# Edge stages of a graph network: TensorE's columns gathered at Pool's marks, picks spread, factors in PSUM

## The chip, the cores and the metric

One core of a Trainium2 chip runs the whole program. The metric is the device time of one execution in microseconds (us), the median of several. TensorE (PE) multiplies matrices, VectorE (DVE) and ScalarE (ACT) work elementwise, Pool (GpSimd) issues the gathers, and SyncE (SP) issues the other transfers. Each engine works through its own program, written out by hand, and meets the others only at semaphores.

## The reference, cut to what matters

There are 12,500 nodes with 16 features each and 412,500 edges, sorted by target (`dst`). Three convolutions (conv stages) and one maximum (max stage) run over the edges.

```
h = relu(layernorm(x))
for i in 0, 1, 2:                                  # conv stages
    W   = (edge_attr[E, 8] @ edge_w[i] + edge_b[i]).reshape(E, 16, 16)
    msg = einsum('ei,eio->eo', h[src], W)          # h of the edge's source node
    h   = relu(norm(segment_sum(msg, dst) + h @ root_w[i] + root_b[i]))
x = x + (h @ pred_w + pred_b)
h = relu(layernorm(x))
x = x + segment_max(h[src] * edge_weight, dst) @ W.T + b   # max stage
```

A message can be written as a table row times factors: the kernel puts `h @ edge_w` of every node in a DRAM table with 16 x 9 = 144 numbers a node (8 features and the bias), fetches the row of the edge's source, multiplies it by the edge's 8 attributes and sums the 9 terms. In the max stage the row is 16 numbers and the factor a single weight.

## The kernel before

**Tiling.** The edges lie as 128 partitions x 3224 columns, in 124 chunks of T = 26 columns. Buffers are doubled (SLOTS = 2: gathered0 and gathered1, idx0 and idx1, xe0 and xe1, hot_key0 and hot_key1), and a loop's body holds two chunks. The source rows of a chunk's columns come in two ways.

- **Pool** gathers TG = 18 columns, each by one indirect DMA of 128 table rows (L464). It waits for the chunk's index columns (`idx`, copied by VectorE at L854) and for nothing else. It counts what has landed in `got`.
- **TensorE** gathers TP = 8 columns from `h` in SBUF. A *step* (`pe_step`) is eight matmuls of one-hot columns against the two parts of h (L635) and one that masks (L637), into one of four PSUM banks. VectorE *picks* the result (L750: a maximum over 25 blocks, 400 numbers to 16) into `xe`, and a bank is free again after its pick. In the conv stages these 16 numbers must still become 144: TensorE *turns* five and then three picked columns (`pe_turn`, a transpose, L646), ScalarE copies the result to xeT (L708), TensorE makes the *product* with edge_w (`pe_product`, L658), and ScalarE copies the rows into the chunk's `gathered` (L720). The max stage needs no turn and no product.

**VectorE's body of a chunk c** (conv): picks 4 and 5 of chunk c + 1; the wait for `got`; multiplication of Pool's 18 columns by the attributes, in place (L223, `attr` in SBUF); pick 6; the wait for the product rows, multiplication of the 8 columns; pick 7; the sum of nine terms over Pool's columns (*total*, L813); the index columns of chunk c + 2 (L854); total of the 8 columns; pick 0 of chunk c + 2; 16 segment scans (L837), with picks 1, 2 and 3 of chunk c + 2 between and behind them. Max stage: multiplication, pick 6, multiplication, indices, pick 7, then the same.

**TensorE's body of a chunk c1** followed by c2, where HEAD = 4 steps of c2 run ahead:

```
steps 4, 5 of c1 | turn 0 | step 6 | product 0 | step 7
one-hots of c2 awaited | steps 0, 1 of c2 | turn 1 of c1 | steps 2, 3 of c2 | product 1 of c1
```

**ScalarE** builds the one-hots of chunk c + 1 or c + 2 (L511, L516, L527, some ten instructions of 128 x 1024; half of them before the first turn's copy, half after product 0), and does the four copies. **SP** loads keys, masks and attributes of later chunks and stores the scans. Every order above is written out by hand; semaphores carry each completion (`s_gath` of a step, `s_pick` of a pick, `s_xt`, `s_xeT`, `s_prod`, `s_rowsG`, `s_idx`, `s_free`).

Of the kernel before, what the change touches and what calls it, by code (L numbers as in the profile page):

```python
# [11 lines left out]
P = 128  # L12
# [22 lines left out]
HEAD = 4  # L35
# [17 lines left out]
def build(nc, io):  # L53
# [11 lines left out]
    with ctx:  # L65
# [81 lines left out]
        pE = pY[0]  # L147
        pG = [b[:, 0:NEAR * D] for b in (pY[0][:, 2, :], pY[1][:, 0, :], pY[1][:, 1, :], pY[1][:, 2, :])]
# [26 lines left out]
        s_abs = sem("s_abs")  # L175
        s_v = sem("s_v")
# [135 lines left out]
        s_pick.n = BANKS  # L312
        credits("act", "scalar", [s_abs] * 2)
# [137 lines left out]
        def pool_gather(name, table, width, steps, iters, ready):  # L451
# [107 lines left out]
        def edges(name, table, width, attr_dram, attr_width, ready, is_max, v_parts, keyed):  # L559
# [4 lines left out]
                c.n for c in (s_gath, s_pick, s_xt, s_xeT, s_prod, s_rowsG, s_abs))  # L564
            loaded = slots(sem, f"s_attr_{name}")
# [100 lines left out]
            def pe_body(e, c1, c2):  # L666
                for j in range(HEAD, HEAD + 2):
                    pe_step(e, c1, j)
                pe_turn(e, c1, 0)
                for j in range(HEAD + 2, TP - 1):  # L670
                    pe_step(e, c1, j)
                pe_product(e, c1, 0)
                pe_step(e, c1, TP - 1)
                if c2 is not None:
                    pe_hots(e, c2)
                    for j in range(2):
                        pe_step(e, c2, j)
                pe_turn(e, c1, 1)
                if c2 is not None:
                    for j in range(2, HEAD):  # L680
                        pe_step(e, c2, j)
                pe_product(e, c1, 1)
# [3 lines left out]
            def pe(e):  # L686
# [4 lines left out]
                pe_hots(e, first)  # L691
                for j in range(HEAD):
                    pe_step(e, first, j)
                pe_body(e, first, (0, 1))
                with e.Fori(0, iters - 1) as i:
                    pe_body(e, (i, 1), (i + 1, 0))
                    pe_body(e, (i + 1, 0), (i + 1, 1))
                pe_body(e, last, None)
# [25 lines left out]
            def act_body(e, c1, c2, c3):  # L724
                if c2 is not None:
                    hots_end(e, *c2, b_abs)
                act_turn(e, c1, 0)
                act_rows(e, c1, 0)
                if c3 is not None:

                    gate(e, "act", s_gath, number(c1) * TP + (TP + b_gath))
                    hots_begin(e, keyed, *c3, b_abs)
                act_turn(e, c1, 1)
                act_rows(e, c1, 1)

            def act(e):
                act_body(e, (0, 0), None, (1, 0))
                act_body(e, (0, 1), (1, 0), (1, 1))
                with e.Fori(1, iters - 1) as i:
                    act_body(e, (i, 0), (i, 1), (i + 1, 0))  # L740
                    act_body(e, (i, 1), (i + 1, 0), (i + 1, 1))
                act_body(e, (iters - 1, 0), last, None)
                act_body(e, last, None, None)
# [12 lines left out]
            def body(e, c, c1, c2, got):  # L756
# [18 lines left out]
                def head_picks(*js):  # L775
                    for j in js:
                        if c2 is not None:
                            pick(e, c2, j)

                def pool_columns_read():  # L780
                    if c2 is not None:
# [5 lines left out]
                next_picks(4, 5)  # L787

                gate(e, "dve", got[s], i * (16 * TG) + 16 * TG)
                gate(e, "dve", loaded[s], i * 16 + 16)  # L790
                if is_max:
                    by = attr1[s].unsqueeze(2).to_broadcast([P, T, D])
                    m_g = mark(tt(e, msg[:, 0:TG, :], g[:, 0:TG, 0:D], by[:, 0:TG, :], ALU.mult))
                    next_picks(6)
# [6 lines left out]
                    next_picks(7)  # L801
                    need(m_p)
                    all_read()
                    next_picks(8, 9)
                else:

                    def product(a, b):
                        g4 = g[:, a:b, :].rearrange("p t (d f) -> p t d f", f=FB)[:, :, :, 0:EF]
                        return mark(tt(e, g4, g4, attr[s][:, a:b, :].unsqueeze(2).to_broadcast(
# [7 lines left out]
                    next_picks(6)  # L817
# [3 lines left out]
                    next_picks(7)  # L821
                    need(m_g)
                    m_tg = total(0, TG)
                    next_picks(8)
                    need(m_tg)
                    pool_columns_read()
                    need(m_p)
                    m_tp = total(TG, T)
                    next_picks(9)
                    need(m_tp)  # L830
                    all_read()
                head_picks(0)
# [3 lines left out]
                for d in range(D):  # L836
# [13 lines left out]
            got = pool_gather(name, table, width, TG, iters, ready)  # L850
# [6 lines left out]
            def vec(e):  # L857
# [7 lines left out]
                for j in range(HEAD):  # L865
                    pick(e, (0, 1), j)
# [441 lines left out]
```

## Time and profile before

| | |
|---|---|
| Time, median of 3 runs | 16249.88 us (16204.79 to 16320.01) |
| Profiled execution | 16232.47 us, its span 16230.6 us |
| Granted TensorE clock, mean | 0.753 |
| Busy share | Pool 59%, PE 57%, PE weight load 46%, VectorE 42%, ScalarE 32% |
| DMA | 59 GB/s in the mean |

Shares are means over stages: conv stages fill the first three quarters of the span, the max stage the last. In the rows, an instruction stands with its line, its engine, its tile (out<-in) and, in a timeline, its start, its duration, and in brackets the idle time ahead of it on its engine with what ended it; "remote" and "issue" mean that no event in the trace ends that wait. A DMA_INDIRECT on Pool is the issue of one gather.

### The profile page before, as it was taken

How to read it: one execution, taken by the hardware profiler on the slowest of the kernel's cores; microseconds unless marked ns; L12 is line 12 of the kernel's file. 1: busy time of each engine (PE TensorE's matmuls, PEld its weight loads, DVE VectorE, ACT ScalarE, POOL GpSimd, SP SyncE). 2: the span in 40 equal slices, each digit the busy share in tenths (PEclk: the TensorE clock that was granted, in tenths of full speed). 3: DMA queues.
4: the chain of work that ended last, by engine and by line, in shares of the span. 5: the costliest groups of instructions: out<-in, count | busy, mean ns of one | idle time of the engine just before them, and what ended most of it. 6: DMA issues, size and time to landing. Idle time of an engine off the chain costs nothing.

```text
span 16230.6 us, 151247 instructions
## 1 busy us (share of the span) xinstructions
PE 9268.4 (57%) x39122; PEld 7445.4 (46%) x39122; DVE 6789.3 (42%) x14702; ACT 5230.2 (32%) x6539; POOL 9551.1 (59%) x9520
## 2 busy tenths in 40 slices
PE   3656556555255656555535655655564566666664
PEld 2545445444144445444434444444443455555553
DVE  3444444444244445445434444444444222222222
ACT  1333333333133333333322333333332333333331
POOL 4656556555555556555554565555566566566666
PEclk7777777777577778777767777777777777777776
DMA  2222222222122222222212222222222111111111
GB/s 70 71 69 70 69 70 70 67 70 68 38 75 65 71 67 73 67 69 69 70 47 75 67 71 68 69 70 68 68 70 56 29 33 32 33 33 32 33 33 21
DMA packets 644281, 960.67 MB, mean 59 GB/s; under 512 B 214304, under 2 KB 407105, under 8 KB 643992
## 3 DMA queue, kind: packets, MB, share of 16 engines
q0 software_dynamic: 304512, 522.11, 15.3%
q1 hardware_dynamic: 339736, 438.20, 8.8%
q8 instruction: 11, 0.18, 0.0%
q14 instruction: 22, 0.18, 0.0%
HBM read 830.14 MB, written 129.43 MB: 59 GB/s over the span
## 4 chain that ended last, share of the span: by engine, by line
PE 39%; another core or an unknown queue 24%; issue 24%; DVE 8%; ACT 2%; POOL 1%; DMA 1%; DVEq 0%; ACTq 0%; SPq 0%; POOLq 0%
PE pY L635 28%; PE pY L658 6%; PE pY L637 4%; DVE msg L813 3%; DVE run L837 2%; DVE xe L750 1%; POOL gathered L464 1%; ACT hot_key L516 1%; DVE gathered L223 1%; PE pT L646 1%; ACT apart L511 0%; ACT not_near L527 0%; DMA edge_w<-in_edge_w 0%; DMA conv_table<-rows 0%
## 5 line engine op out<-in xcount | busy, mean ns | idle before, releaser
L464 POOL DMA_INDIRECT gathered<-conv_table,idx x6696 | 6857.6, 1024 | 5001.9 <-DVE idx L854 2879.8
L635 PE MATMUL pY<-part,hot_key 128*128 128x400 f32 x31744 | 7892.0, 402 | 1329.0 <-issue 881.5
L635 PEld LDWEIGHTS pY<-part,hot_key 128*128 128x128 f32 x31744 | 6612.9, 216 | 1800.4 <-issue 1135.9
L750 DVE TENSOR_REDUCE xe<-pY 128x16 f32<-128x400 f32 x3968 | 2191.1, 567 | 8558.6 <-remote 6245.8
L511 ACT ACTIVATE apart<-keys,zone_lane 128x1024 f16<-128x1024 f16 x1984 | 2169.4, 1141 | 2863.3 <-remote 1548.0
L658 PE MATMUL pY<-edge_w,xeT 80*128 80x432 f32 (+1 forms) x2232 | 1267.2, 693 | 3159.1 <-issue 2605.6
L464 POOL DMA_INDIRECT gathered<-max_table,idx x2232 | 2125.7, 952 | 1319.4 <-issue 650.1
L658 PEld LDWEIGHTS pY<-edge_w,xeT 80*128 80x128 f32 x2232 | 533.1, 262 | 3527.0 <-issue 3023.8
L516 ACT ACTIVATE hot_key<-apart 128x1024 fp32r<-128x1024 f16 x1984 | 1975.2, 1043 | 0.2 <-issue 0.2
L720 ACT COPY gathered<-pY 128x432 f32<-128x432 f32 x1116 | 498.7, 481 | 3580.2 <-remote 1934.1
L637 PE MATMUL pY<-near_mask,not_near 128*128 128x400 bf16 x3968 | 1469.6, 370 | 187.7 <-issue 187.1
L813 DVE TENSOR_REDUCE msg<-gathered 128x288 f32<-128x2592 f32 x744 | 1560.8, 2098 | 0.2
L837 DVE TENSOR_TENSOR_SCAN run<-same,run,msg 128x26 f32<-128x26 f32 x7936 | 1512.2, 261 | 1.0 <-DVE msg L813 0.5
L223 DVE TENSOR_TENSOR gathered<-gathered,attr 128x2304 f32<-128x2304 f32 x744 | 1400.6, 1883 | 7.2 <-issue 7.1
L708 ACT COPY xeT<-pT 80x128 f32<-80x128 f32 x744 | 188.1, 253 | 3540.4 <-remote 2909.6
L646 PE MATMUL pT<-ident,xe 128*80 128x128 f32 x744 | 225.7, 303 | 1368.0 <-DVE xe L750 1133.4
L637 PEld LDWEIGHTS pY<-near_mask,not_near 128*128 128x128 bf16 x3968 | 405.0, 102 | 979.0 <-issue 978.3
L646 PEld LDWEIGHTS pT<-ident,xe 128*80 128x80 f32 x744 | 89.7, 121 | 1488.3 <-DVE xe L750 1212.0
L527 ACT ACTIVATE not_near<-nears,zone_lane 128x1024 bf16<-128x1024 f16 x496 | 562.4, 1134 | 0.0
L464 POOL DMA_INDIRECT gathered<-scanned,idx x392 | 374.8, 956 | 192.1 <-issue 123.3
L395 PE MATMUL pT<-ident,hs 128*113 128x128 f32 x70 | 28.7, 425 | 437.5 <-ACT hs L370 326.3
L395 PEld LDWEIGHTS pT<-ident,hs 128*113 128x113 f32 x70 | 16.5, 243 | 444.3 <-ACT hs L370 255.1
(113 smaller groups left out, 942.3 us busy)
## 6 DMA issues: line engine op xcount, KB each, us to landing
keys<-key_rows SPq DMA_DIRECT2D x496, 256.0 KB
nears<-near_rows SPq DMA_DIRECT2D x496, 256.0 KB
gathered<-conv_table,idx POOLq DMA_INDIRECT x6696
scanned<-run SPq DMA_DIRECT2D x496, 208.0 KB
attr<-in_attr SPq DMA_DIRECT2D x372, 104.0 KB
gathered<-max_table,idx POOLq DMA_INDIRECT x2232
conv_table<-rows SPq DMA_DIRECT2D x42, 504.0 KB, 3.2
gathered<-scanned,idx POOLq DMA_INDIRECT x392
```

The costliest lines, as they stand in the source:

```text
L223: return e.tensor_tensor(out, a, b, op)
L464: e.indirect_dma_start(out=G[s][:, t, 0:width], out_offset=None, in_=table[:, :], in_offset=bass.IndirectOffsetOnAxis(ap=idx[s][:, t:t + 1 ...
L511: e.activation(apart[k][:, :], keys[s][:, :], ACT.Abs, bias=zone_lane[:, z:z + 1]).then_inc(s_abs.sem, 1)
L516: e.activation(hot_key[s][:, z, :], apart[k][:, :], ACT.Relu, bias=1.0, scale=-1.0).then_inc(s_abs.sem, 1)
L527: e.activation(not_near[s][:, :], nears[s][:, :], ACT.Abs, bias=zone_lane[:, ZONES:ZONES + 1], scale=FAR).then_inc(s_hotk[s].sem, 1)
L635: e.matmul(pG[bank], hot_key[s][:, z, j * P:(j + 1) * P], part[:, z * NEAR:(z + 1) * NEAR, :], start=(z == 0 and k == 0), stop=False)
L637: e.matmul(pG[bank], not_near[s][:, j * P:(j + 1) * P], near_mask[:, :, :], start=False, stop=True).then_inc(s_gath.sem, 1)
L658: ins = e.matmul(pE[:, q, 0:m * ROW], xeT[:, :], edge_w[:, k * ROW:(k + m) * ROW], start=True, stop=True)
L720: ins = e.copy(G[s][:, at + k:at + k + m, :], pE[:, q, 0:m * ROW].rearrange("p (t c) -> p t c", c=ROW))
L750: e.tensor_reduce(xe[s][:, j * D:(j + 1) * D], pG[j % BANKS].rearrange("p (r d) -> p d r", d=D), AX.X, ALU.max).then_inc(s_pick.sem, 1)
L813: return mark(e.tensor_reduce(msg[:, a:b, :].rearrange("p t d -> p (t d)"), g[:, a:b, :].rearrange("p t (d f) -> p (t d) f", f=FB), AX.X, ...
L837: ins = e.tensor_tensor_scan(run[s][:, :, d], flags, msg[:, :, d], run[1 - s][:, T - 1, d:d + 1], ALU.add if is_max else ALU.mult, ALU.max ...
```

## The change

- **TensorE** no longer runs ahead of the chunk. Its body of a chunk is: one-hots; steps 0 to 5; turn 0; step 6; product 0; step 7; turn 1; product 1. Ahead of each step it also waits for a mark of Pool's in the same chunk.
- **Pool** adds one to `s_pace` ahead of its gathers 0, 1, 3, 5, 7, 8, 10 and 12 of a chunk (SPARE = 4 gathers stand behind the last mark).
- **VectorE** picks eight columns of chunk c + 1 in the body of c: 0 and 1 about Pool's total and ahead of the indices, 2 and 3 about the total of the 8 columns, 4 and 5 after eight scans each, 6 and 7 at the end. The total of Pool's columns and the indices come ahead of the multiplication of the 8 columns. In the max stage the indices come after pick 0.
- **ScalarE** builds all of the next chunk's one-hots at the start of a body, and copies the attributes (208 columns; 26 in the max stage) into PSUM (`pA`, the second bank of pT) between the two halves' copies. VectorE multiplies from there.

```diff
+        pA = pT[1]
@@ pool_gather
                         for t in range(steps):
+                            if t in paces:
+                                e.sem_inc(s_pace.sem, 1)
                             e.indirect_dma_start(
@@ edges: TensorE
-            def pe_body(e, c1, c2):
-                for j in range(HEAD, HEAD + 2):
-                    pe_step(e, c1, j)
-                pe_turn(e, c1, 0)
...
+            def pe_pace(e, c, k):
+                gate(e, "pe", s_pace, number(c) * TP + (b_pace + k + 1))
+
+            def pe_body(e, c):
+                pe_hots(e, c)
+                for j in range(TH):
+                    pe_pace(e, c, j)
+                    pe_step(e, c, j)
+                if TP - TH > 2:
+                    pe_pace(e, c, TH)
+                    pe_step(e, c, TH)
+                pe_turn(e, c, 0)
+                for j in range(TH + (TP - TH > 2), TP - 1):
+                    pe_pace(e, c, j)
+                    pe_step(e, c, j)
+                pe_product(e, c, 0)
+                pe_pace(e, c, TP - 1)
+                pe_step(e, c, TP - 1)
+                pe_turn(e, c, 1)
+                pe_product(e, c, 1)
@@ edges: ScalarE
+            def act_factors(e, c):
+                i, s = c
+                gate(e, "act", loaded[s], i * 16 + 16)
+                gate(e, "act", s_factors_read, number(c) + b_facread)
+                e.copy(pA[:, 0:T * attr_width], attr[s][:, :, :].rearrange("p t f -> p (t f)")[:, 0:T * attr_width]
+                       ).then_inc(s_factors.sem, 1)
+
+            def act_body(e, c, c1):
+                if c1 is not None:
+                    gate(e, "act", s_gath, number(c) * TP + b_gath)
+                    hots_begin(e, keyed, *c1, b_abs)
+                    hots_end(e, *c1, b_abs)
+                act_turn(e, c, 0)
+                act_rows(e, c, 0)
+                act_factors(e, c)
+                act_turn(e, c, 1)
+                act_rows(e, c, 1)
@@ edges: VectorE, conv
                     m_g = product(0, TG)
-                    next_picks(6)
+                    next_picks(0)
+                    need(m_g)
+                    m_tg = total(0, TG)
+                    next_picks(1)
+                    need(m_tg)
+                    pool_columns_read()
                     gate(e, "dve", s_rowsG, n * 2 + (2 + b_rg))
                     m_p = product(TG, T)
-                    next_picks(7)
...
+                    next_picks(2)
                     need(m_p)
+                    e.sem_inc(s_factors_read.sem, 1)
                     m_tp = total(TG, T)
-                    next_picks(9)
+                    next_picks(3)
...
                     if d % 8 == 7:
-                        head_picks(1 + d // 8)
-                head_picks(3)
+                        next_picks(4 + d // 8)
+                next_picks(*range(6, TP))
```

On VectorE, in the first half of a conv loop's body (chunk in gathered1, the next chunk's picks into xe0), from the multiplication of Pool's columns to the indices, before:

```order
L223 TENSOR_TENSOR gathered1<-gathered1,attr1 128x288x8
L191 REGISTER_ALU
L750 TENSOR_REDUCE xe0<-pY1 128x16
L191 ISA
L223 TENSOR_TENSOR gathered1<-gathered1,attr1 128x128x8
L191 REGISTER_ALU
L750 TENSOR_REDUCE xe0<-pY1 128x16
L191 ISA
L813 TENSOR_REDUCE msg<-gathered1 128x288
L191 REGISTER_ALU
L854 ISA
L854 TENSOR_SCALAR idx1<-src 128x18
```

The two picks are 6 and 7; 4 and 5 stand ahead of the first row. The same stretch after:

```order
L227 TENSOR_TENSOR gathered1<-gathered1,pT1 128x288x8
L195 ISA
L769 TENSOR_REDUCE xe0<-pY0 128x16
L195 ISA
L829 TENSOR_REDUCE msg<-gathered1 128x288
L195 REGISTER_ALU
L769 TENSOR_REDUCE xe0<-pY1 128x16
L195 REGISTER_ALU
L870 ISA
L870 TENSOR_SCALAR idx1<-src 128x18
L195 ISA
L227 TENSOR_TENSOR gathered1<-gathered1,pT1 128x128x8
```

The picks ahead of the indices are now 0 and 1 of the next chunk, and the multiplication of the 8 columns has moved behind the indices.

On TensorE, at the end of a chunk in the conv loop, before (each pair of L635 and L637 is one step):

```order
L635 MATMUL pY<-part,hot_key 128x400 x8
L637 MATMUL pY<-near_mask,not_near 128x400
L191 REGISTER_ALU
L635 MATMUL pY<-part,hot_key 128x400 x8
L637 MATMUL pY<-near_mask,not_near 128x400
L191 REGISTER_ALU
L646 MATMUL pT<-ident,xe 80x128
L191 REGISTER_ALU
L635 MATMUL pY<-part,hot_key 128x400 x8
L637 MATMUL pY<-near_mask,not_near 128x400
```

These are steps 0 and 1 of the next chunk, turn 1 of this chunk, and step 2 of the next. After:

```order
L644 MATMUL pY<-part,hot_key 128x400 x8
L646 MATMUL pY<-near_mask,not_near 128x400
L195 REGISTER_ALU
L655 MATMUL pT<-ident,xe 80x128
L195 REGISTER_ALU
L667 MATMUL pY<-edge_w,xeT 128x432
L195 REGISTER_ALU
L195 ISA
L644 MATMUL pY<-part,hot_key 128x400 x8
L646 MATMUL pY<-near_mask,not_near 128x400
```

Now step 7, turn 1 and product 1 of this chunk stand in a row, and step 0 of the next chunk, behind its waits for one-hots and mark, follows them.

## Rows read from the trace of the kernel before

**Rows 1.** Source view of L464: durations ns (least/median/most), first and last start.

```profile
L464 POOL DMA_INDIRECT gathered<-conv_table,idx x2232: 939/947/3318, 245.3 to 4129.0; - x186
L464 POOL DMA_INDIRECT gathered<-max_table,idx x2232: 939/947/1219, 12662.9 to 16059.1; - x186
```

**Rows 2.** Waits of Pool: total us, count, longest.

```profile
POOL gathered L464 <- DVE idx L854: 3501.1, 403, 59.4
```

**Rows 3.** The page's groups: busy us, mean ns, idle ahead and its ending.

```profile
L464 POOL DMA_INDIRECT gathered<-conv_table,idx x6696 | 6857.6, 1024 | 5001.9 <-DVE idx L854 2879.8
L750 DVE TENSOR_REDUCE xe<-pY 128x16 f32<-128x400 f32 x3968 | 2191.1, 567 | 8558.6 <-remote 6245.8
```

**Rows 4.** Timeline of one conv chunk: start, duration us, engine, line, tile.

```profile
3008.82 0.95 POOL L464 DMA_INDIRECT gathered<-conv_table,idx  x1 [13.30 <-DVE idx L854]
...
3014.66 0.34 PE L637 MATMUL pY<-near_mask,not_near 128*128 128x400 bf16 x1
3015.01 0.31 PE L646 MATMUL pT<-ident,xe 128*80 128x128 f32 x1
3016.66 0.34 PE L637 MATMUL pY<-near_mask,not_near 128*128 128x400 bf16 x1
...
3023.68 0.57 DVE L750 TENSOR_REDUCE xe<-pY 128x16 f32<-128x400 f32 x1 [8.73 <-issue]
3024.18 2.55 DVE L223 TENSOR_TENSOR gathered<-gathered,attr 128x2304 f32<-128x2304 f32 x1
3025.07 2.47 POOL L464 DMA_INDIRECT gathered<-conv_table,idx  x1 [0.30 <-issue]
...
3030.72 0.57 DVE L750 TENSOR_REDUCE xe<-pY 128x16 f32<-128x400 f32 x1 [4.00 <-remote]
3031.59 1.65 POOL L464 DMA_INDIRECT gathered<-conv_table,idx  x1 [0.30 <-issue]
3034.34 0.57 DVE L750 TENSOR_REDUCE xe<-pY 128x16 f32<-128x400 f32 x1 [1.91 <-PE pY L637]
...
3035.00 0.28 PE L646 MATMUL pT<-ident,xe 128*80 128x128 f32 x1
...
3037.84 0.18 DVE L854 TENSOR_SCALAR idx<-src 128x18 int32 x1 [0.17 <-DVE msg L813]
3038.82 0.94 POOL L464 DMA_INDIRECT gathered<-conv_table,idx  x1 [5.58 <-DVE idx L854]
```

**Rows 5.** Timeline of one chunk of the max stage.

```profile
13515.00 0.94 POOL L464 DMA_INDIRECT gathered<-max_table,idx  x1 [4.69 <-DVE idx L854]
...
13521.98 0.34 PE L637 MATMUL pY<-near_mask,not_near 128*128 128x400 bf16 x1
...
13530.66 0.57 DVE L750 TENSOR_REDUCE xe<-pY 128x16 f32<-128x400 f32 x1 [5.82 <-remote]
...
13540.50 0.57 DVE L750 TENSOR_REDUCE xe<-pY 128x16 f32<-128x400 f32 x1 [8.90 <-remote]
...
13542.16 0.94 POOL L464 DMA_INDIRECT gathered<-max_table,idx  x1 [4.74 <-DVE idx L854]
```

**Rows 6.** Timeline, conv, in and after 36 gathers without a pause.

```profile
3060.11 0.95 POOL L464 DMA_INDIRECT gathered<-conv_table,idx  x1 [0.30 <-DVE idx L854]
...
3089.86 0.26 ACT L708 COPY xeT<-pT 80x128 f32<-80x128 f32 x1 [29.35 <-remote]
...
3095.05 0.57 DVE L750 TENSOR_REDUCE xe<-pY 128x16 f32<-128x400 f32 x1 [3.84 <-PE pY L637]
```

**Rows 7.** Groups by form: busy us, mean ns, idle ahead.

```profile
L370 ACT COPY hs<-h 128x112 f32 x60 | 17.1, 284 | 40.2 <-remote 20.2 <-issue 11.8 <-PE pT L395 7.7
L223 DVE TENSOR_TENSOR agg<-agg,pY 128x392 f32<-128x392 f32 x12 | 5.9, 557 | 0.3
L223 DVE TENSOR_TENSOR gathered<-gathered,attr 128x2304 f32<-128x2304 f32 x372 | 948.7, 2550 | 7.2 <-issue 7.1
```

**Rows 8.** Windows: us, busy of PE, PEld, DVE, ACT, POOL (instructions), clock, DMA, GB/s.

```profile
3064.00:3088.00 24.00, 0.00 (x0) 0.00 (x0) 2.03 (x9) 0.00 (x0) 15.94 (x17) 0.50 0.23 55
```

More of the change, by code:

```diff
@@ L448, in node_product, with pool_gather @@
                     bump(c, it)
-        def pool_gather(name, table, width, steps, iters, ready):
+        def pool_gather(name, table, width, steps, iters, ready, paces=()):
             got = slots(sem, f"s_got_{name}")
@@ L690, in pe @@
                     e.wait_ge(s_rows[s].sem, rows_taken[s])
[L691 to L694, printed above, removed]
+                pe_body(e, first)
                 with e.Fori(0, iters - 1) as i:
-                    pe_body(e, (i, 1), (i + 1, 0))
-                    pe_body(e, (i + 1, 0), (i + 1, 1))
-                pe_body(e, last, None)
+                    pe_body(e, (i, 1))
+                    pe_body(e, (i + 1, 0))
+                pe_body(e, last)
             on("tensor")(pe)
@@ L722, in act_rows @@
                 ins.then_inc(s_rowsG.sem, 1)
[L724 to L734, printed above, removed]
+            def act_factors(e, c):
[14 more added lines that the diff above has]
+                act_rows(e, c, 1)
             def act(e):
-                act_body(e, (0, 0), None, (1, 0))
-                act_body(e, (0, 1), (1, 0), (1, 1))
+                act_body(e, (0, 0), None)
+                act_body(e, (0, 1), (1, 0))
                 with e.Fori(1, iters - 1) as i:
[L740 to L743, printed above, removed]
+                    act_body(e, (i, 0), (i, 1))
+                    act_body(e, (i, 1), (i + 1, 0))
+                act_body(e, (iters - 1, 0), last)
+                act_body(e, last, None)
             on("scalar")(act)
@@ L754, in edges, with body @@
             base = [0]
-            def body(e, c, c1, c2, got):
+            def body(e, c, c1, more, got):
                 i, s = c
@@ L773, in next_picks @@
                             pick(e, c1, j)
[L775 to L778, printed above, removed]
                 def pool_columns_read():
-                    if c2 is not None:
+                    if more:
                         indices(e, (i + 1, s))
@@ L843, in body @@
                     if d % 8 == 7:
-                        head_picks(1 + d // 8)
-                head_picks(3)
+                        next_picks(4 + d // 8)
+                next_picks(*range(6, TP))
                 gate(e, "dve", s_run[s], i + (b_run[s] + 1))
                 assert marks[0] == MARKS
-            got = pool_gather(name, table, width, TG, iters, ready)
+            got = pool_gather(name, table, width, TG, iters, ready, [k * (TG - SPARE) // TP for k in range(TP)])
             def indices(e, c):
@@ L864, in vec @@
                     pick(e, (0, 0), j)
-                for j in range(HEAD):
-                    pick(e, (0, 1), j)
                 with e.Fori(0, iters - 1) as i:
-                    body(e, (i, 0), (i, 1), (i + 1, 0), got)
-                    body(e, (i, 1), (i + 1, 0), (i + 1, 1), got)
-                body(e, (iters - 1, 0), last, None, got)
-                body(e, last, None, None, got)
+                    body(e, (i, 0), (i, 1), True, got)
+                    body(e, (i, 1), (i + 1, 0), True, got)
+                body(e, (iters - 1, 0), last, False, got)
+                body(e, last, None, False, got)
                 s_step.n += MARKS * CHUNKS
```

45 lines of the change are left out of this document (18 added, 27 removed).

## The prediction

> **What bounds the kernel now.** I read the groups first, then the waits of Pool, then the timeline of two conv chunks and of two chunks of the max stage. The four edge stages fill the program: Pool's first gather of a chunk follows the last chunk's after (4129.0 - 245.3 - 21.3) / 123 = 31.4 us in a conv stage and (16059.1 - 12662.9 - 21.3) / 123 = 27.4 us in the max stage [rows 1] (21.3 is 17 gathers at 1.25: 0.95 and 0.30 between). 372 chunks of 31.4 and 124 of 27.4 are 15.1 of the 16.2 ms. No engine is full. Pool's 18 gathers take 22.4 us of a chunk undisturbed; the rest it waits for the next index columns, 3501 us in all [rows 2]. VectorE, which hands them out, stands 8559 us before its picks, the most of it put down to nothing that the trace knows [rows 3].
>
> The timeline tells what that is. In the conv stage TensorE's step is recorded at 3014.66 and 3016.66, but VectorE can pick these columns only at 3023.68 and 3030.72, 8.7 and 13.7 us after the recorded ends [rows 4]; between them VectorE is idle. In the max stage a step recorded at 13521.98 is picked at 13530.66 [rows 5]. So a step's completion reaches the others late, whatever is drawn as its end. I call such a completion **held**. Held completions come only while Pool gathers, from some 5 us after a run of gathers begins; a few get through singly, and all are out a fixed time after the run's first gather: 3008.82 to 3034.34 is 25.5 us for 18 gathers, 13515.00 to 13540.50 the same, and 3038.82 to 3089.86 is 51.0 us for 36 gathers without a pause between [rows 4 to 6]. That is 1.42 us a gather. It holds for a run that took 24.4 us, with gathers of 2.47 us in it, as for one of 22.4 us. I call that moment the **release**. Today's cycle is then: release, pick 7, total, indices, first gather: 3034.34 to 3038.82, 4.5 us, and 25.5 + 4.5 = 30.0 is one of the common conv periods. In the max stage pick 6, a short multiplication and the indices give 1.7 us, and 27.1 [rows 5].
>
> **The change part by part.** In a chunk c of a conv stage TensorE has twelve completions that somebody waits for: eight steps, two transposes, two products.
>
> Columns at Pool's marks. Pool adds eight increments to a chunk. The waits of TensorE for them cost what they hold up. The indices for chunk c + 2 leave VectorE in the body of c, after pick 1 of c + 1, so when Pool starts that run TensorE has yet to do steps 4 or 5 to 7 of c + 1, whose marks are all past. The marks bind only in a stage's first chunks. I take nothing for them; as Pool is not what is late before the release, 18 gathers could be 3 us longer (22.4 against 25.5) at no price.
>
> Picks spread, and TensorE's order. Before, steps 0 to 3 of the next chunk stand ahead of this chunk's second transpose and product, so VectorE has four columns in hand; now nothing of the next chunk stands ahead of them. The indices wait for fewer columns, but these columns now stand behind the second transpose and product. After the indices VectorE multiplies, picks, totals, picks, and scans eight times before pick 4: 1.2 + 0.6 + 1.4 + 0.6 + 1.6 and the gaps, some 6 us, so that the first transpose is issued some 5 to 6 us after Pool's first gather, where the holding begins. Left for the held part are transpose 0, step 6, product 0 and step 7, one behind the other. Before, it was step 5, transpose 0, step 6 and product 0, and step 7 came at the release. I let step 7 come at the release again.
>
> From there the chain to the next run's first gather is, in us:
> - pick 7 and transpose 1: 3034.34 to 3035.28, 0.95 [rows 4]; ScalarE meanwhile copies product 0 and the factors (a copy of 112 columns takes 0.28, so 208 some 0.35 [rows 7]), and begins xeT after 1.4;
> - xeT, product 1, step 0 of the next chunk, up to its pick: 3089.86 to 3095.05, 5.2 [rows 6]. This was at a granted clock of 0.50, the 1.2 GHz level, where the clock falls while TensorE stands [rows 8]. If it stays at 2.4 GHz, half of the 4.9 that are TensorE's goes: 2.8;
> - pick 0 and total, as pick 7 and total before: 3034.34 to 3037.84, 3.5 [rows 4], and pick 1, 0.6: 4.1;
> - indices to gather: 3037.84 to 3038.82, 1.0 [rows 4].
>
> That is 11.7, or 9.3 with the fast clock. I take four parts of the first to one of the second, as TensorE has only two steps to do between the run's 8th and 25th us: 11.2. The period becomes 25.5 + 11.2 = 36.7, against 31.4: +5.3, times 372 is +1972. The ends are 34.8 (+1265) and, if a completion is late as in the pairs of runs today, 38 (+2455).
>
> Attributes from PSUM. One copy a chunk on ScalarE, counted above; 496 of them, some 170 us on an engine busy a third of the time. VectorE's multiplications cost the same: 392 columns with one operand in PSUM took 557 ns, 1.42 ns a column with its fixed part, and 2304 from SBUF took 2550, 1.11 [rows 7]; with a fixed part of 0.1 the two agree to 0.1 us in 2.5. What it takes away is the blocking: beside the multiplication at 3024.18 a gather took 2.47 instead of 0.95 [rows 4]. Conv gathers have a mean of 1024 ns and a median of 947 [rows 1, 3]: 18 x 0.077 = 1.4 us a chunk. I take nothing for it, since the release stays at 25.5 whether the run is 24.4 or 22.4; it might even cost, since the transpose of 3015.01 got through while that gather stood. The page "SBUF — State Buffer" of the Trainium skill (Who interferes with whom) says that a VectorE instruction with two SBUF inputs contends with a GpSimd instruction that reads SBUF; the trace agrees. Were Pool's run the bound, that rule would be worth 372 x 1.4 = 520 us; by the rows it is worth nothing.
>
> Max stage. Indices now wait for pick 0 of the next chunk rather than picks 4 to 6, but TensorE may not begin step 0 before its mark. Steps 6 and 7 and step 0 of the next chunk fall into the held part, where two come through singly and the third at the release. Release, pick 0, a multiplication, indices, gather: 27.1 plus 0.3 for pick order, times 124: +37. If step 0 comes through earlier, runs follow without a pause, and two of them take 51.0 and a chain of some 10: between -1.0 and +3.0 a chunk, -124 to +372.
>
> Nothing outside the edge stages moves. The profiled execution took 16232.5 (span 16230.6), 0.1% under the median of 16249.9; the sum is made on it: 16232 + 1972 + 37 = **18241**.
>
> **Rivals.** First, TensorE is not held any more, since its columns come evenly. Then Pool never waits and a chunk takes Pool's 22.4: 372 x 9.0 + 124 x 5.0 = 3968 less, 12264; if the 25.5 stays as a floor, 372 x 5.9 + 124 x 1.9 = 2430 less, 13802; halfway, 15000. For it: held completions cost 8559 us, the largest single item, and without them neither engine has more than its busy time to do, 13.7 us a chunk on VectorE and 18.7 on TensorE (42% and 57% of the span over 496 chunks). Against it: in the max stage TensorE stood idle for most of the run and its one step was still held until the release, so it is not TensorE's own load. The same page of the skill says that TensorE and ScalarE never wait on anyone; by that rule this rival would be the forecast. The rows of the release speak against it.
>
> Second, the chain behind the release starts early: if step 7 gets through 5.3 us before the release, transpose 1 is held in its place, but the rest is as today and the time stays within 1%, 16070 to 16390. It needs four single completions by the 20th us. Third, the same but less, 16400 to 17300.
>
> **How the numbers follow.** Forecast (17300 to 18900) 0.60; the first rival 0.24, half of it under 14700; the second 0.09; the third 0.07. 1% is about what a measurement of this kernel can tell from no change, as its three runs lie 0.7% apart. Faster 0.25, same 0.08, slower 0.67. The likeliest case alone spans 17300 to 18900. To hold 8 in 10 the range takes in half of the first rival and ends at 18800: 14700 to 18800.
>
> **What would show it.** In the trace of the changed kernel: conv periods of 35 to 38 between first gathers; Pool's wait for indices grown from 7 to some 14 us a chunk; conv gathers near 0.95 us in the mean; VectorE's multiplications near 2.5 us; the first pick of a chunk waiting some 5 us behind a product on TensorE; completions in a burst 25.5 us after a run's first gather; TensorE's waits for marks near zero. Conv periods under 28 with picks close behind their steps would make the forecast wrong; picks late while Pool stands would show that Pool's gathers are not what holds them.

## The result and the profile after

The changed kernel took 18215.86 us (median of 10 runs, 18095.5 to 18235.92), the kernel before 16306.72 beside it: ratio 1.1173, 95% interval 1.1145 to 1.1202. The profiled execution took 18227.54 (span 18225.7), and the median is 25 under the forecast. Pool's first gathers show where it went; the source view of the conv and of the max gathers, as in [rows 1]:

```profile
L471 POOL DMA_INDIRECT gathered<-conv_table,idx x2232: 938/944/980, 247.0 to 4746.3; - x186
L471 POOL DMA_INDIRECT gathered<-max_table,idx x2232: 938/944/1464, 14542.3 to 18053.2; - x186
```

A conv chunk takes (4746.3 - 247.0 - 21.2) / 123 = 36.4 us instead of 31.4, a chunk of the max stage 28.4 instead of 27.4. That is 372 x 5.0 + 124 x 0.9, 1970 of the 1995 between the two profiled executions. Pool's waits and the page's groups, which answer to [rows 2, 3]:

```profile
POOL gathered L471 <- DVE idx L870: 6059.9, 489, 59.9
```

```profile
L471 POOL DMA_INDIRECT gathered<-conv_table,idx x6696 | 6323.5, 944 | 7387.6 <-DVE idx L870 5307.7
...
L769 DVE TENSOR_REDUCE xe<-pY 128x16 f32<-128x400 f32 x3968 | 2238.2, 567 | 10721.8 <-remote 8059.8
```

Pool's gathers became shorter, its wait for indices 2559 us longer; VectorE stands 2163 us longer ahead of its picks. The timeline of one conv chunk, which answers to [rows 4], has the forecast's chain in it:

```profile
3009.65 0.94 POOL L471 DMA_INDIRECT gathered<-conv_table,idx  x1 [14.54 <-DVE idx L870]
...
3018.64 0.34 PE L646 MATMUL pY<-near_mask,not_near 128*128 128x400 bf16 x1
...
3026.66 0.57 DVE L769 TENSOR_REDUCE xe<-pY 128x16 f32<-128x400 f32 x1 [10.76 <-remote]
...
3030.98 0.82 ACT L730 COPY gathered<-pY 128x432 f32<-128x432 f32 x2 [15.95 <-issue]
...
3035.16 0.57 DVE L769 TENSOR_REDUCE xe<-pY 128x16 f32<-128x400 f32 x1 [7.93 <-remote]
...
3036.43 0.26 ACT L718 COPY xeT<-pT 80x128 f32<-80x128 f32 x1 [4.39 <-PE pT L655]
...
3041.07 0.57 DVE L769 TENSOR_REDUCE xe<-pY 128x16 f32<-128x400 f32 x1 [2.88 <-PE pY L646]
...
3044.81 0.17 DVE L870 TENSOR_SCALAR idx<-src 128x18 int32 x1
...
3045.86 0.94 POOL L471 DMA_INDIRECT gathered<-conv_table,idx  x1 [14.03 <-DVE idx L870]
```

Step 7 is recorded at 3018.64 and picked at 3035.16, 25.5 us after the run's first gather. From there pick 7, turn 1, product 1, step 0, pick 0, total, pick 1 and indices lead to the next gather at 3045.86, 10.7 us. Two completions came through singly: step 6, picked at 3026.66, and product 0, copied by ScalarE at 3030.98. The windows from the first gather to the end of step 7, of the held stretch, of its last 2 us, and of the chain (columns as in [rows 8]):

```profile
3009.65:3018.98 9.33, 9.00 (x46) 7.11 (x44) 6.26 (x22) 2.05 (x3) 7.20 (x8) 1.00 0.58 144
...
3018.98:3035.00 16.02, 0.00 (x0) 0.00 (x0) 0.57 (x1) 1.06 (x3) 9.81 (x11) 0.63 0.21 52
...
3033.10:3035.10 2.00, 0.00 (x0) 0.00 (x0) 0.00 (x0) 0.00 (x0) 0.00 (x0) 0.50 0.00 0
...
3035.10:3046.30 11.20, 9.99 (x42) 8.22 (x43) 8.26 (x8) 7.61 (x9) 0.44 (x1) 0.77 0.00 0
```

For 16 us TensorE has nothing recorded; its work is done in the 9 us ahead of that and in the chain. In the last 2 us ahead of the release nothing is recorded at all: Pool has issued its last gather, and the DMA share is 0.00. So what the release still waits for then is neither Pool's issuing nor the transfer of the rows, as far as the trace shows them.

### The profile page after: what moved, and what is told of

Its sections match the earlier page's. It is cut to its first block, busy times and chain, and to the rows that moved or that the text cites. A ratio compares the mean times of both kernels' runs of the same rounds, so it can differ in the third digit from the quotient of the medians.

```text
span 18225.7 us, 162732 instructions
## 1 busy us (share of the span) xinstructions
PE 9279.9 (51%) x39122; PEld 7474.3 (41%) x39122; DVE 6687.9 (37%) x14702; ACT 5346.0 (29%) x7035; POOL 9004.4 (49%) x9520
## 4 chain that ended last, share of the span: by engine, by line
another core or an unknown queue 41%; PE 23%; DVE 17%; issue 15%; POOL 2%; DMA 1%; ACT 1%; DVEq 1%; ACTq 0%; SPq 0%; POOLq 0%
PE pY L644 15%; DVE run L853 6%; DVE msg L829 4%; DVE xe L769 4%; PE pY L667 4%; PE pY L646 2%; POOL gathered L471 2%; DVE gathered L227 2%; PE pT L655 1%; ACT xeT L718 1%; DVEq L195 0%; DMA conv_table<-rows 0%; DMA edge_w<-in_edge_w 0%; DVE idx L870 0%
## 5 line engine op out<-in xcount | busy, mean ns | idle before, releaser
L471 POOL DMA_INDIRECT gathered<-conv_table,idx x6696 | 6323.5, 944 | 7387.6 <-DVE idx L870 5307.7
L644 PEld LDWEIGHTS pY<-part,hot_key 128*128 128x128 f32 x31744 | 6707.4, 218 | 1849.2 <-issue 1775.9
L769 DVE TENSOR_REDUCE xe<-pY 128x16 f32<-128x400 f32 x3968 | 2238.2, 567 | 10721.8 <-remote 8059.8
L655 PE MATMUL pT<-ident,xe 128*80 128x128 f32 x744 | 275.8, 371 | 6378.8 <-DVE xe L769 6250.9
L227 DVE TENSOR_TENSOR gathered<-gathered,pT 128x2304 f32<-128x2304 f32 x744 | 1399.5, 1881 | 2.8 <-ACT pT L740 0.4
L667 PE MATMUL pY<-edge_w,xeT 80*128 80x432 f32 (+1 forms) x2232 | 1184.8, 646 | 250.9 <-ACT xeT L718 202.5
L667 PEld LDWEIGHTS pY<-edge_w,xeT 80*128 80x128 f32 x2232 | 463.2, 231 | 492.7 <-ACT xeT L718 310.6
```

The source lines that it names most:

```text
L227: return e.tensor_tensor(out, a, b, op)
L471: e.indirect_dma_start(out=G[s][:, t, 0:width], out_offset=None, in_=table[:, :], in_offset=bass.IndirectOffsetOnAxis(ap=idx[s][:, t:t + 1 ...
L644: e.matmul(pG[bank], hot_key[s][:, z, j * P:(j + 1) * P], part[:, z * NEAR:(z + 1) * NEAR, :], start=(z == 0 and k == 0), stop=False)
L655: e.transpose(pT[0][0:TH * D, 0:P], xe[c[1]][:, a * D:(a + TH) * D], ident[:, :]).then_inc(s_xt.sem, 1)
L667: ins = e.matmul(pE[:, q, 0:m * ROW], xeT[:, :], edge_w[:, k * ROW:(k + m) * ROW], start=True, stop=True)
L769: e.tensor_reduce(xe[s][:, j * D:(j + 1) * D], pG[j % BANKS].rearrange("p (r d) -> p d r", d=D), AX.X, ALU.max).then_inc(s_pick.sem, 1)
```

## The experiments

Chips differ: the kernel before took 16976 to 17242 on the chips of the experiments. The changed kernel itself was not run beside them; its relatives without pauses that do all the work took 18255 to 18376, 6 to 8% above the kernel before, where the result has 12%. Why the kernel before is slower on those chips is not shown. Ratios are to runs on the same chip.

**Pool's marks.** No pace ahead of a step, no increments on Pool:

```diff
             def pe_pace(e, c, k):
-                gate(e, "pe", s_pace, number(c) * TP + (b_pace + k + 1))
+                return
```

> The changed kernel without Pool's marks: TensorE's steps no longer wait for them, everything else stays. Theory (completions of TensorE are held while Pool gathers, a conv chunk is 25.5 us to the release and a chain of 11 behind it): the marks are past when TensorE comes to them, so nothing changes, 18216 within 1%, conv period 36.4; in the max stage, where step 0 of the next chunk waits for a mark, at most 1 us a chunk less (-120). Rival (the marks are what makes the change slow): most of the 1900 comes back, 16300 to 16800.

Measured: 18294.2 (18290.13 to 18301.24), 1.0759 of before, 95% interval 1.0701 to 1.0818. The marks cost nothing: without them it is 0.4% above the changed kernel's own time, not below it.

**Half of Pool's gathers.**

```diff
                             if t in paces:
                                 e.sem_inc(s_pace.sem, 1)
+                            if t in left_out:
+                                continue
...
-                gate(e, "dve", got[s], i * (16 * TG) + 16 * TG)
+                gate(e, "dve", got[s], i * (16 * 9) + 16 * 9)
```

Gathers 9 to 17 are left out (`left_out`), and VectorE waits for nine.

> The changed kernel with Pool gathering 9 of its 18 columns in the edge stages; the other 9 are left out (they stay zero). VectorE, ScalarE and TensorE do what they did. Theory: the release comes 9 x 1.42 = 12.75 us after the run's first gather, and the chain behind it stays 11 us: conv period 24, max stage 16 to 20, in all 12000 to 12600. Rival (TensorE's own load or order makes its completions late): the picks stay as late as they are, the period stays near 36, 18200.

Measured: 12328.29 (one execution). The timeline has a run's first gather and the picks at the release:

```profile
3020.89 0.95 POOL L473 DMA_INDIRECT gathered<-conv_table,idx  x1 [13.01 <-DVE idx L872]
...
3033.77 1.06 DVE L771 TENSOR_REDUCE xe<-pY 128x16 f32<-128x400 f32 x2 [6.62 <-remote]
```

12.9 us from gather to release, half of 25.5, with the same work on TensorE. The number of gathers sets the release: a conv period falls to 24.3 in the mean.

**One matmul of nine in a step.**

```diff
-                for z in range(ZONES):
-                    for k, part in enumerate(parts):
-                        e.matmul(pG[bank], hot_key[s][:, z, j * P:(j + 1) * P],
-                                 part[:, z * NEAR:(z + 1) * NEAR, :], start=(z == 0 and k == 0), stop=False)
                 e.matmul(pG[bank], not_near[s][:, j * P:(j + 1) * P], near_mask[:, :, :],
-                         start=False, stop=True).then_inc(s_gath.sem, 1)
+                         start=True, stop=True).then_inc(s_gath.sem, 1)
```

> The changed kernel with one of nine matmuls in each step: the eight one-hot matmuls are left out, the masking one stays and completes the step (the gathered values are then wrong). Theory: the release stays at 25.5 us; of the chain step 0 becomes some 2.5 us shorter, so a conv period of 34, in all about 17400. Rival (TensorE's load): with an eighth of the work the completions come at once, Pool's own 22 to 25.5 us bound the chunk, 13000 to 14200.

Measured: 14616.74 (one execution), between the two. The timeline, from a run's first gather to the next run's:

```profile
3029.45 0.94 POOL L471 DMA_INDIRECT gathered<-conv_table,idx  x1 [10.94 <-DVE idx L866]
...
3052.07 1.03 DVE L765 TENSOR_REDUCE xe<-pY 128x16 f32<-128x400 f32 x2
...
3079.68 0.57 DVE L765 TENSOR_REDUCE xe<-pY 128x16 f32<-128x400 f32 x1 [2.36 <-PE pY L642]
...
3084.47 0.95 POOL L471 DMA_INDIRECT gathered<-conv_table,idx  x1 [10.24 <-DVE idx L866]
```

and TensorE's instructions from that first gather to 3052:

```profile
3029.45:3052.00 22.55, 9.03 (x18) 3.26 (x18) 20.19 (x50) 10.98 (x15) 17.14 (x18) 0.50 0.37 93
```

Completions are still held, and the release still comes at 1.40 us a gather (50.2 for 36). But the hold began 22 us into the run, not 5, after 18 matmuls; in the full kernel 46 are recorded in the first 9 us. So two chunks' indices got out per release, and two chunks share one chain: 55.0 / 2 = 27.5. The release follows Pool's gathers, but when the hold begins does not follow them alone: with the same gathers and less work on TensorE it began later.

**Pauses on Pool, groups of three.**

```diff
                             ).then_inc(got[s].sem, 16)
+                            if steps == TG and t % 3 == 2:
+                                e.memset(pause[:, 0:512], 0.0).then_inc(s_pause.sem, 1)
+                                gate(e, "pool", s_pause, (i * SLOTS + s) * (TG // 3) + (b_pause + t // 3 + 1))
```

> The changed kernel with a pause on Pool after every third gather of the edge stages (a memset of 128 x 512 of its own, whose end Pool awaits; roughly 1 us). Theory A (the hold is a backlog that grows over consecutive gathers and starts some 5 us into a run): a pause after 3 gathers, 4.25 us at 1.42, lets it run empty, TensorE is no longer held, and the chunk is Pool's run of about 28 us: conv -8, in all near 15100. Theory B (completions are held from the run's start to its end whatever the pauses): the run becomes 28 us or so and the chain of 11 stays behind it, 39 to 40 a conv chunk, 19200 to 19800.

Measured: 15779.61 (15778.18 to 15781.53), 0.928 of before, 0.9229 to 0.933. The first gathers of two groups in the timeline, and the page's groups:

```profile
3000.77 0.95 POOL L474 DMA_INDIRECT gathered<-conv_table,idx  x1 [0.99 <-POOL pause L479]
...
3005.65 0.95 POOL L474 DMA_INDIRECT gathered<-conv_table,idx  x1 [0.89 <-issue]
```

```profile
L474 POOL DMA_INDIRECT gathered<-conv_table,idx x6696 | 6356.8, 949 | 3649.9 <-issue 3363.3
...
L777 DVE TENSOR_REDUCE xe<-pY 128x16 f32<-128x400 f32 x3968 | 2261.2, 570 | 4149.8 <-PE pY L654 3777.9
```

Picks now wait for the step that is recorded as their releaser, 3778 of 4150 us, and no longer for something unknown. A group takes 4.88 us, six of them 29.3, and the first conv stage has (3915.1 - 247.1) / 124 = 29.6 a chunk from its first gather to its last: Pool is the bound. Theory A holds, B falls: 6.8 us a chunk more to do for Pool (4.88 for 3.75, six times) makes the kernel 2500 us faster than the one without marks on the same chip. The time is 680 us above A's figure, since a pause costs 1.13 us and a chunk is 29.6, not 28.

**Rows of a gather.** `k = P // 2`:

```diff
-                                out=G[s][:, t, 0:width], out_offset=None, in_=table[:, :],
-                                in_offset=bass.IndirectOffsetOnAxis(ap=idx[s][:, t:t + 1], axis=0)
+                                out=G[s][0:k, t, 0:width], out_offset=None, in_=table[:, :],
+                                in_offset=bass.IndirectOffsetOnAxis(ap=idx[s][0:k, t:t + 1], axis=0)
```

> The changed kernel with each gather of the edge stages fetching 64 rows instead of 128; the other half is left out (those partitions stay zero). Issue of a gather should stay near 0.95 us. Theory A (what holds TensorE goes by rows): 0.71 us a gather is less than the 1.25 at which they are issued, nothing piles up, TensorE is not held, Pool's own 22.4 us bound a chunk: 12300 to 13000. Theory B (it goes by gathers, whatever their size): release still at 25.5 us, 18250.

Measured: 18173.84 (one execution). A run's first gather and its last held pick:

```profile
3125.19 0.90 POOL L471 DMA_INDIRECT gathered<-conv_table,idx  x1 [14.99 <-DVE idx L870]
...
3150.78 0.57 DVE L769 TENSOR_REDUCE xe<-pY 128x16 f32<-128x400 f32 x1 [6.52 <-remote]
```

25.6 us with half the rows: theory B. What holds TensorE goes by gathers, not by rows. (In 54 of 369 conv periods pick 7 came earlier and the period was under 34; why is not shown.)

**Factors from SBUF again**, in both kinds of stage:

```diff
-                    factors = pA[:, 0:T * EF].rearrange("p (t f) -> p t f", f=EF)
+                    factors = attr[s]
```

> The changed kernel with VectorE's multiplications reading the attributes from SBUF again (the copy into PSUM stays, nobody reads it). Theory: one or two gathers a chunk stand beside the multiplication, Pool's run grows by 1.4 us to some 23.6, the release stays at 25.5: 18250 to 18300 within 1%. Rival (Pool's run counts): 1.4 us x 372 more, +520, +2.9%.

Measured: 18376.19 (18353.9 to 18398.43). The changed kernel itself was not run on that chip; against its time elsewhere it is 0.9% more, against the kernel without marks 0.4%. The first conv stage:

```profile
L471 POOL DMA_INDIRECT gathered<-conv_table,idx x2232: 941/947/1075, 247.7 to 4758.4; - x186
```

(4758.4 - 247.7 - 21.3) / 123 = 36.5 a chunk, +0.1; the other two conv stages have up to +0.3. But this does not decide between theory and rival, because what both took for granted did not come: Pool's run did not grow by 1.4. The page's group:

```profile
L471 POOL DMA_INDIRECT gathered<-conv_table,idx x6696 | 6404.1, 956 | 7390.7 <-DVE idx L871 5308.4
```

956 ns a gather against 944 are 0.2 us a chunk. In the changed order the large multiplication follows pick 7, at the release, when Pool's gathers are over, so it has little to block from either memory. Of the 80 ns by which conv gathers became shorter (1024 to 944), 68 came with the new order and 12 with the factors. Factors in PSUM are worth next to nothing in this kernel; that a longer run of Pool's is free ahead of the release rests on the rows of the kernel before alone.

**Shorter pauses**: the memset 128 x 32 instead of 128 x 512.

> As the run with groups of three gathers, but with a memset of 128 x 32 in the pause: the pause shrinks from 1.1 us to some 0.6, three gathers take 4.36 us instead of 4.87. Theory (what holds TensorE works off a gather in 1.42 us, 4.25 for three, and must run empty): 4.36 is still enough, TensorE is not held, a chunk is Pool's 26.2 to 26.5 us: about 14200. Rival (the pause itself lets completions through, in proportion to its length): with half the pause picks wait again, over 15800.

Measured: 14594.73 (14593.62 to 14595.73), 0.8587 of before, 0.8549 to 0.8625: the fastest of all that leave nothing out, and 10% under the lowest median of before on any chip. Timeline of a pause, and Pool's wait for indices:

```profile
3000.03 0.95 POOL L474 DMA_INDIRECT gathered<-conv_table,idx  x1 [0.89 <-issue]
...
3002.54 0.95 POOL L474 DMA_INDIRECT gathered<-conv_table,idx  x1 [0.30 <-issue]
3003.49 0.14 POOL L479 MEMSET pause<- 128x32 f32 x1
3004.44 0.95 POOL L474 DMA_INDIRECT gathered<-conv_table,idx  x1 [0.81 <-POOL pause L479]
```

```profile
POOL gathered L474 <- DVE idx L878: 60.8, 1, 60.8
```

Three gathers take 4.41 here (3000.03 to 3004.44) and 4.53 in the mean, six of them 27.2, and so much is a conv chunk: 400 us more than expected, and no step back towards 15800. Pool waits for indices 61 us in the whole program instead of 6060: it is the bound again. The hold is not gone to the last: of the 8060 us that VectorE waited ahead of its picks on "remote" in the changed kernel, 859 are left; with the longer pauses it was under 40.

**The kernel before with the same pauses** (128 x 512):

> The kernel before with the same pauses as the run with groups of three (memset of 128 x 512). Theory (the hold is all that tells the two kernels apart): without it both are bound by Pool, 29.2 to 29.6 a chunk, so within 2% of 15780. Rival (the change's order or marks gain or lose something of their own): it stays apart by 5% or more.

Measured: 16466.03 (16463.78 to 16472.31), 0.9688 of before, 0.9645 to 0.9731; 4.3% above the changed kernel with these pauses (on another chip, where before took 17005 against 16976). Pool waits for indices 61 us in all here and 60 there, so both are bound by Pool, and what is left between them is Pool's. Its group on the page:

```profile
L467 POOL DMA_INDIRECT gathered<-conv_table,idx x6696 | 7158.8, 1069 | 3554.7 <-issue 2684.2
```

A conv gather takes 1069 ns in the mean here and 949 there, 18 x 0.12 = 2.2 us a chunk, times 372 some 800 us against 686 measured. The long gathers are those beside VectorE's multiplication of two SBUF operands: in this trace 931 conv gathers overlap one and take 1817 ns in the mean, the others 948. In the changed kernel with these pauses 1680 overlap a multiplication that has its factors in PSUM, and take 948. 4.3% lies between the theory's 2% and the rival's 5%: the hold is not all that tells the two apart.

**One pause in the middle**: `t % 9 == 8`, 128 x 512.

> The changed kernel with a pause after every ninth gather (memset of 128 x 512, 1.1 us as in the groups of three). Theory (a backlog of 1.42 us a gather that must run empty): the next nine start 12.3 us after the first gather, the backlog of the first nine ends at 12.75, so it does not run empty and TensorE stays held until 25.5; conv period 36 to 37, 18100 to 18400. Rival (any pause in which Pool awaits its own work lets all completions through): there are two releases a chunk, the period falls to Pool's 24.5 or a little more, 13500 to 15500.

Measured: 16741.69 (one execution), and neither of the two. Timeline:

```profile
2991.76 0.95 POOL L474 DMA_INDIRECT gathered<-conv_table,idx  x1 [6.71 <-DVE idx L878]
...
3002.73 0.54 POOL L479 MEMSET pause<- 128x512 f32 x1
3004.08 0.95 POOL L474 DMA_INDIRECT gathered<-conv_table,idx  x1 [0.81 <-POOL pause L479]
3004.68 0.82 ACT L738 COPY gathered<-pY 128x432 f32<-128x432 f32 x2 [7.79 <-remote]
...
3008.92 0.57 DVE L777 TENSOR_REDUCE xe<-pY 128x16 f32<-128x400 f32 x1 [8.84 <-remote]
...
3017.60 0.58 DVE L777 TENSOR_REDUCE xe<-pY 128x16 f32<-128x400 f32 x1 [5.54 <-remote]
```

The last pick shown, of step 0 of the next chunk, came at 25.8 us, as if there were no pause. But product 0 had come through at 12.9 us (3004.68), step 7 at 17.2 (3008.92), and turn 1 and product 1 followed without delay, so only step 0 was left to the release, and this period is 30.6 (32.9 in the mean of the first conv stage). 12.9 us is also the release with nine gathers alone. So a pause too short to empty the backlog let four completions through and left the last release where it was.

**A longer one**: the memset 128 x 2048.

> As the run before, the memset four times as long (128 x 2048, pause 2.7 us). Theory: the next nine start 13.9 us after the first, 1.2 us after the backlog has run empty; a second release a chunk, and in it and the 4 us behind it step 6, product 0 and step 7 get through. Pool's own run becomes the bound, 28 to 30 a chunk: 15000 to 16000, faster than the run before it although its pauses are 3.2 us a chunk longer. Rival (pauses do not matter at this place): run and chain both grow, 40 a chunk, 19800.

Measured: 14778.59 (one execution). Timeline of a first gather, the pause, the pick in it and the next first gather:

```profile
2999.27 0.95 POOL L474 DMA_INDIRECT gathered<-conv_table,idx  x1 [1.28 <-issue]
...
3010.22 1.82 POOL L479 MEMSET pause<- 128x2048 f32 x1
3012.20 0.57 DVE L777 TENSOR_REDUCE xe<-pY 128x16 f32<-128x400 f32 x1 [4.09 <-remote]
3012.85 0.95 POOL L474 DMA_INDIRECT gathered<-conv_table,idx  x1 [0.81 <-issue]
```

For the third time something comes out 12.9 us after the first of nine gathers, whatever pause follows them: the gathers set this time, not the pause. The next nine start 0.6 us after it. Pool is the bound, 27.5 a chunk (the memset was shorter than supposed, hence 220 us under the expected range). Pauses 2.6 us a chunk longer than in the run before make it 1960 us faster, on one chip.

**Groups of four and three**, with short pauses: `PAUSES = (3, 7, 11, 14, 17)`.

> As the run with short pauses (memset 128 x 32), with pauses after gathers 4, 8, 12, 15 and 18 of a chunk: groups of 4, 4, 4, 3, 3. Theory: four gathers and a pause take 5.66 us, as long as the backlog of four (5.67), so it just runs empty or carries over a few hundredths; one pause less a chunk: 26.1 to 26.4 a chunk, 14050 to 14250. Rival (the backlog must be empty for longer than an instant): completions are held across groups of four, picks wait, over 14600.

Measured: 15068.76 (14936.73 to 15079.36), 0.8741 of before. Pool's wait for indices:

```profile
POOL gathered L475 <- DVE idx L879: 821.1, 173, 60.6
```

Pool waits for indices again, 821 us against 61 with groups of three, and VectorE's waits on "remote" ahead of its picks are 3295 us against 859. The time is in the rival's range: 5.66 us for a backlog of 5.67 is not enough. Whether the backlog must be empty for some time, or is 5.73 (at the 1.43 a gather of the runs of nine), the run does not tell.

**Indices ahead of the picks**, no pauses:

```diff
                     m_g = product(0, TG)
-                    next_picks(0)
                     need(m_g)
                     m_tg = total(0, TG)
-                    next_picks(1)
                     need(m_tg)
                     pool_columns_read()
+                    next_picks(0, 1)
```

> The changed kernel, no pauses, with the indices ahead of picks 0 and 1 (conv: multiplication, total, indices, then the picks; max stage: indices ahead of pick 0). The path from the release to the next gather loses product 1 and step 0 of TensorE: 7.1 us instead of 11.2. If the chain behind the release were all, the conv period would be 32.6, in all about 16850. Theory of what comes of it: TensorE's work behind the release is as long as before, the holding begins 4.5 us after the earlier first gather, so only steps 0 to 2 of the next chunk get through ahead of it, and turn 0, product 0 and step 7 follow the next release, 4 to 5 us: 36 to 37 again, within 2% of 18250.

Measured: 18255.11 (18249.74 to 18260.16), nothing gained. Timeline from one release to the next:

```profile
3016.45 1.06 DVE L769 TENSOR_REDUCE xe<-pY 128x16 f32<-128x400 f32 x2 [10.73 <-remote]
...
3022.00 0.57 DVE L769 TENSOR_REDUCE xe<-pY 128x16 f32<-128x400 f32 x1 [4.50 <-PE pY L646]
...
3029.16 0.94 POOL L471 DMA_INDIRECT gathered<-conv_table,idx  x1 [16.16 <-DVE idx L868]
...
3054.68 1.06 DVE L769 TENSOR_REDUCE xe<-pY 128x16 f32<-128x400 f32 x2 [12.09 <-remote]
```

From pick 7 at 3022.00 to the gather it is 7.2 us, as worked out; but pick 7 itself comes 5.5 us after the release, since turn 0, product 0 and step 7 are now left to it. 12.7 and 25.5 make 38.2 here; other periods are 33.4, and the mean is 36.3.

## Why the prediction was right, and where it missed

**The hold and the release** carried it: 25.5 us in the changed kernel as before, and shown to come from Pool's gathers by halving them (12.9), by emptying the backlog (next to no hold), and by leaving TensorE's work out (the release stays). The first rival, no hold with evenly spread columns, is out. The Trainium skill, page "SBUF — State Buffer", section Who interferes with whom, says in its rules on the ports to SBUF that TensorE and ScalarE never wait on anyone. Taken as widely as the first rival takes it, this does not hold here, and the measurement decides: beside Pool's gathers TensorE's completions reach the others up to 16 us late (3018.98 to 3035.16). Whether a port to SBUF has a part in that, no run here shows.

**The chain** was forecast at 11.2 and is 10.7 in the timeline shown: pick 7 to xeT took 1.3 (1.4 in the sum), xeT to pick 0 4.6 (5.2, or 2.8 at the fast clock; the granted clock over the chain was 0.77), pick 0, total and pick 1 3.7 (4.1), indices to gather 1.05 (1.0). Over the conv chunks of this trace the chain's median is 11.2, with 5.2 from xeT to pick 0, and the release's is 25.4. The period is 36.4 for 36.7.

**What was held** is not quite what the forecast has. It leaves transpose 0, step 6, product 0 and step 7 to the held part, one behind the other. But transpose 0 came through at once, its copy at 3014.77, 5.1 us after the run's first gather; the other three were all recorded by 3018.98, and then step 6 and product 0 came through singly and step 7 at the release. The time depended only on the last of these, which the forecast took over from the kernel before.

**The marks and the factors** at no price: so measured, but for the factors the reason was wrong. The forecast credits them with taking 1.4 us of blocking a chunk from Pool's run; the run with factors in SBUF shows 0.2, and the new order of the multiplications took the rest. Its working on the multiplication also has a slip: with a fixed part of 0.1 us its two rates lie 0.24 us apart in 2.5, not 0.1; measured, the large one takes 2549 ns from PSUM and 2550 from SBUF. The condition put beside it, that blocking counts once Pool's run is the bound, held: there the two kernels lie 686 us apart, 1.8 a conv chunk, more than the 1.4 worked out. The rule of the same page of the Trainium skill on two SBUF inputs beside Pool agrees with that (1069 against 949 ns a gather).

**The max stage** was mis-sized: +0.3 forecast, +0.9 measured. Its chain grew from [rows 5]'s 1.7 us to 3.1:

```profile
14904.03 0.49 PE L644 MATMUL pY<-part,hot_key 128*128 128x400 f32 x1 [0.91 <-issue]
14905.43 0.49 PE L646 MATMUL pY<-near_mask,not_near 128*128 128x400 bf16 x1 [0.91 <-issue]
14905.49 1.05 DVE L769 TENSOR_REDUCE xe<-pY 128x16 f32<-128x400 f32 x2 [7.87 <-remote]
...
14908.54 0.94 POOL L471 DMA_INDIRECT gathered<-max_table,idx  x1 [6.25 <-DVE idx L870]
...
14933.95 1.06 DVE L769 TENSOR_REDUCE xe<-pY 128x16 f32<-128x400 f32 x2 [5.09 <-remote]
```

At the release, 25.4 us after the run's first gather, two picks come in a row, and pick 0 and two multiplications still lie between them and the indices (14905.49 to 14908.54). The step that failed is that two of steps 6, 7 and 0 come through singly ahead of the release: all three came at it. It is 80 us in all; in the conv stages 0.3 us too much, 110 us, nearly cancels it. So that the median lies only 25 us from the forecast is in part luck, the more so as the sum starts from 16232 and the kernel before took 16307 beside the changed one: the forecast rise is 2009, the measured one 1909.

The same lines show something that neither the forecast nor the word "held completion" has. The last matmuls of step 0 start 1.40 us apart, TensorE idle for 0.91 ahead of each, and inside a step the program has no wait. So TensorE's own matmuls are kept back too, here by the 1.4 us in which a gather is worked off.

**The start of the hold**, put at some 5 us into a run, is not a fixed time: with one matmul of nine it was 22 us. The forecast for that run missed by 2800 us for this reason; the forecast of the change hardly depended on it, since TensorE's load stayed.

What the pacing would have needed was on the other side. It is not TensorE that has to be spread over Pool's gathers, but Pool's gathers that have to leave gaps. With the gaps, the changed kernel is the better of the two by 4%, by its shorter gathers; without them, its longer chain behind the release costs 12% on the chip of the result.

What stays open: what it is that works off a gather in 1.42 us and keeps TensorE back, why a few completions come through singly, and what sets the start. That it is a backlog is inferred from the times; no event in the traces shows one. Whether the kernel before with factors in PSUM and short pauses would match the fastest run was not tried.

## What to carry to other kernels

When an engine waits and no recorded end explains it, measure the wait from other engines' events: here it ended some 1.42 us per gather after a run of gathers began. An engine that is not the bound can still hold another one back, and a pause on it can be worth more than any order of work on the one that waits. A shorter path behind such a release gains nothing if the work it passed by must then be done behind the next one.

## What the hardware showed unexpectedly

- Completions of TensorE are held beside a run of indirect gathers, and all are out 1.40 to 1.43 us per gather after its start, with 128 rows or 64 in a gather, 144 numbers or 16 in a row. In the last 2 us of it no transfer is recorded any more.
- Matmuls of one step, with no wait between them in the program, start 1.40 us apart late in a hold (14904.03 and 14905.43).
- A wait of Pool for its own memset of 0.14 us costs 0.65 us between two gathers (1.90 from start to start, for 1.25). After three gathers that is enough to end nearly all of the hold, after four it is not; after nine a pause of 2.33 us is enough for a second release a chunk.
